# Decoder block with top-2 experts: an opening group in two halves, feed-forward tiles that start four places into the attention's drain

## The diff under test

- The opening group (batch 0, group 0) is normalised, projected, rotated and stacked in two halves of 256 tokens; the first score waits for the first half, the third step for the second. The high parts are stacked before the low part is made.
- The projection weights are loaded by group into separate tiles; one value tile of the first batch is made ahead of the first score instead of three, the others at places 0 to 11. Batch 1's inputs, the cross-attention's weights and its first context are loaded at later places.
- Groups 1 to 4 have places of their own for projection and rotation (groups 2 to 4 some places earlier), and keys in a second bank for groups 1 to 4.
- A step's weighing is issued together at its second place instead of one part at each place.
- The shared tiles begin at place 4 of the drain instead of 20, with two places of the remaining attention between the steps of a tile; the last batch's cross-attention is drawn together. The first weights are split at places 54 to 64 of the last batch, beside its last steps.

```diff
+WEIGH_HEAD = 1
-DRAINED = BATCHES * PLACES + 20
+FFN_PLACE = BATCHES * PLACES + 4
+EARLY_QUERIES = {1: (2, 2, 3, 3), 2: (-2, -2, -1, -1), 3: (-2, -2, -1, -1), 4: (45, 45, 46, 46)}
+EARLY_KEYS = {1: (4, 4, 5, 5), 2: (0, 0, 1, 1), 3: (0, 0, 1, 1), 4: (47, 47, 48, 48)}
+EARLY_RAW = {1: (4, 6), 2: (0, 2), 3: (0, 2), 4: (47, 49)}
+EARLY_SUM = {1: (6, 8), 2: (2, 4), 3: (2, 4), 4: (49, 51)}
+FIRST_VALUES = ((-1, -1, -1, -1), (0, 0, 1, 1), (7, 7, 8, 8), (10, 10, 11, 11))
...
-        G_BANK, U_BANK, HT_BANK, Y_BANK, COUNT_BANK = 0, 1, 2, 5, 7
+        G_BANK, U_BANK, HT_BANK, Y_BANK, COUNT_BANK = 0, 1, 5, 3, 7
-        SPLIT_PLACES = tuple(BATCHES * PLACES + at for at in (3, 5, 7, 9, 11, 13))
+        SPLIT_PLACES = tuple((BATCHES - 1) * PLACES + at for at in (54, 56, 58, 60, 62, 64))
-        BOTH_PLACE, COUNT_PLACE, SUM_PLACE, EXPERT_PLACE, ROW_PLACE, SLOT_PLACE = 30, 31, 32, 33, 34, 35
+        BOTH_PLACE, COUNT_PLACE, SUM_PLACE, EXPERT_PLACE, ROW_PLACE, SLOT_PLACE = 27, 28, 29, 30, 31, 32
-        TABLE_PLACE = 41
+        TABLE_PLACE = 38
...
+            def stack_high(G, i, half=0, cols=slice(0, TOKENS), done=stacked):
+                sp.wait_ge(rope_high, unit(G, i, half) + 1)
+                for j in ((0, 1), (0, 2))[i]:
+                    sp.dma_start(stacks[G % 2][i][j * HDIM:(j + 1) * HDIM, :, cols].bitcast(F32),
+                                 rope_b[i][:, cols]).then_inc(done, 16)
+            def stack_low(G, i, half=0, cols=slice(0, TOKENS), done=stacked):
+                j = (2, 1)[i]
+                sp.wait_ge(rope_done, unit(G, i, half) + 1)
+                sp.dma_start(stacks[G % 2][i][j * HDIM:(j + 1) * HDIM, :, cols].bitcast(F32),
+                             rope_a[i][:, cols]).then_inc(done, 16)
...
-                        act.wait_ge(s_mm, ALL_STEPS * GH)
+                        act.wait_ge(s_mm, (ALL_STEPS - TT) * GH)
                     high_part(0, 0, SPLIT_PLACES.index(place))
...
             def scores(n, h):
-                if i == 0 and h == 0:
+                if n == 0 and h == 0:
+                    pe.wait_ge(stacked_first, STACK)
+                if h == 0 and (i == 0 and G or n == 2):
                     pe.wait_ge(stacked, (G + 1) * STACK)
...
-                if n is not None and h <= n % TT:
-                    weigh(n, h)
+                if n is not None and h == WEIGH_HEAD:
+                    weigh(n)
...
+            for half in range(2):
+                for t in (2 * half, 2 * half + 1):
+                    if half:
+                        pe.wait_ge(norm1.copied, t - 1)
+                    turn_tile(norm1, 0, t, X_BANK + t % 2)
+                pe.wait_ge(norm1.copied, 2 * half + 2)
+                for i in range(2):
+                    pe.wait_ge(wqk_loaded[i], 16)
+                    project_qk(0, i, range(CC), FIRST_QK_BANKS[half][i], HALVES[half])
+            pe.wait_ge(wv_loaded, 16)
+            values(0, 0, range(CC), FIRST_VALUE_BANKS[0])
+            pe.wait_ge(wqk_more, (GROUPS - 1) * 2 * 16)
+            for place in range(FFN_PLACE):
+                attend(place)
             for place in range(SHARED_PLACES):
                 for half in range(2):
-                    cross(DRAINED + 2 * place + half)
+                    attend(FFN_PLACE + 2 * place + half)
...
                     if j == 0:
                         pe.wait_ge(lo_made, WC)
+                        pe.wait_ge(s_masked, ALL_STEPS * GH)
                     gate_up(shared, j, 0, range(CC // 2))
```

More of the change, by code:

```diff
@@ L108, in build, with stack_slot, group_weights @@
         assert (2 + CC + 4) * TOKENS >= 2 * CC * EDIM + NF * DIM
[L110 to L113, removed]
+        def stack_slot(slot):
+            return [sb(f"{name}{slot}", [3 * HDIM, GH, TOKENS], F32R) for name in ("qs", "ks")]
+        def group_weights(g):
+            return sb(f"wqk{g}", [P, CC, 2 * P])
+        stacks = [stack_slot(0), None]
+        wv_sb = sb("wv_sb", [P, CC, DIM])
+        wqk = [None] * GROUPS
+        wqk[3], wqk[2] = group_weights(3), group_weights(2)
         v_sb = sb("v_sb", [P, TT, DIM])
         assert WEIGH_LAG == TT
-        probs = [sb(f"probs{i}", [P, GH, (i + 1) * P]) for i in range(TT)]
+        probs = [sb(f"probs{i}", [P, GH, (i + 1) * P]) for i in range(2)]
+        mask = sb("mask", [P, TOKENS])
+        wqk[1], wqk[0] = group_weights(1), group_weights(0)
+        stacks[1] = stack_slot(1)
+        probs += [sb(f"probs{i}", [P, GH, (i + 1) * P]) for i in range(2, TT)]
         probsT = [sb(f"probsT{i}", [P, GH, (TT - 1 + i) * P]) for i in range(2)]
@@ L181, in build, with weight_slot @@
         gu_hi, d_hi, gu_lo, d_lo = [], [], [], []
-        for k in range(2):
+        def weight_slot(k):
             gu_hi.append(sb(f"gu_hi{k}", [P, 2 * CC, EDIM], F32R))
@@ L245, in build, with qk_bank, qk_places, unit @@
         S_BANK, T_BANK, O_BANK, QK_BANK, X_BANK = 0, 2, 4, 5, 6
-        FIRST_QK_BANKS = (QK_BANK, O_BANK)
-        FIRST_VALUE_BANKS = (T_BANK, T_BANK + 1, QK_BANK)
-        EARLY_VALUES = len(FIRST_VALUE_BANKS)
-        SPLIT_PLACES = tuple(BATCHES * PLACES + at for at in (3, 5, 7, 9, 11, 13))
+        HALVES = (slice(0, TOKENS // 2), slice(TOKENS // 2, TOKENS))
+        FIRST_QK_BANKS = ((QK_BANK, O_BANK), (T_BANK, T_BANK + 1))
+        FIRST_VALUE_BANKS = (T_BANK, T_BANK + 1, QK_BANK, O_BANK)
+        def qk_bank(G, i):
+            if i and G <= GROUPS:
+                return O_BANK if G == 1 else X_BANK
+            return QK_BANK
+        def qk_places(G):
+            if G <= GROUPS:
+                return EARLY_QUERIES[G], EARLY_KEYS[G]
+            return (QUERIES, KEYS) if G % GROUPS else (FIRST_QUERIES, FIRST_KEYS)
+        def unit(G, i, half=0):
+            return 2 * G + i + 2 if G else 2 * half + i
+        def value_places(b):
+            return (FIRST_VALUES, FIRST_VALUE_COPIES) if b == 0 else (VALUES, VALUE_COPIES)
+        SPLIT_PLACES = tuple((BATCHES - 1) * PLACES + at for at in (54, 56, 58, 60, 62, 64))
         CONSTS, LANE_PART = 7, 4
@@ L282, in group_start, with units_at @@
             return b * PLACES + (g - 1) * STEPS if g else (b - 1) * PLACES
-        def units_at(place, first_at, at):
-            return [(G, i) for G in range(1, ALL_GROUPS) for i, when in enumerate(at if G % GROUPS else first_at)
+        def units_at(place, early_at, first_at, at):
+            return [(G, i) for G in range(1, ALL_GROUPS)
+                    for i, when in enumerate(early_at[G] if G in early_at else at if G % GROUPS else first_at)
                     if group_start(G) + when == place]
@@ L305, in build @@
         x_more = [sem(f"x_more{b}") for b in range(1, BATCHES)]
-        WA_PARTS = ((0, P), (DIM, DIM + P), (2 * DIM, 3 * DIM), (P, DIM), (DIM + P, 2 * DIM))
-        wa_loaded = [sem(f"wa_loaded{part}") for part in range(len(WA_PARTS))]
+        wqk_loaded = [sem("wq_loaded"), sem("wk_loaded")]
+        wv_loaded = sem("wv_loaded")
+        wqk_more = sem("wqk_more")
         tables_loaded = sem("tables_loaded")
@@ L462, in _ @@
-            for i in range(2):
[L463 to L492, removed]
+            wa_v = waT.rearrange("(c p) n -> p c n", p=P)
@@ new lines, in load_group_weights @@
+            def load_group_weights(g, i, loaded):
+                col = i * DIM + g * P
+                sp.dma_start(wqk[g][:, :, i * P:(i + 1) * P], wa_v[:, :, col:col + P]).then_inc(loaded, 16)
+            for t in range(TT // 2):
+                sp.dma_start(acc[:, t, :], x_v[0][:, t, :]).then_inc(x_loaded[t], 16)
+            for i in range(2):
+                load_group_weights(0, i, wqk_loaded[i])
+            sp.dma_start(cos_sb[:], cosT).then_inc(tables_loaded, 16)
+            sp.dma_start(sin_sb[:], sinT).then_inc(tables_loaded, 16)
@@ new lines, in _ @@
+            for t in range(TT // 2, TT):
+                sp.dma_start(acc[:, t, :], x_v[0][:, t, :]).then_inc(x_loaded[t], 16)
+            sp.dma_start(wv_sb[:], wa_v[:, :, 2 * DIM:3 * DIM]).then_inc(wv_loaded, 16)
+            for g in range(1, GROUPS):
+                for i in range(2):
+                    load_group_weights(g, i, wqk_more)
+            for half, done in enumerate((stacked_first, stacked)):
+                for i in range(2):
+                    stack_high(0, i, half, HALVES[half], done)
+                    stack_low(0, i, half, HALVES[half], done)
@@ L501, in _ @@
             BEFORE_LAST = 8
-            sp.wait_ge(yT_done, BATCHES * GROUPS)
-            load_tokens(0)
+            X3_PLACE = 2 * PLACES + 18
+            FIRST_TOKENS = (BATCHES - 1) * PLACES + 56
+            WEIGHTS_PLACE = group_start(ALL_GROUPS - 1) + ROPE_SUM[1]
+            for place in range(FFN_PLACE):
+                for G, i in units_at(place, EARLY_SUM, FIRST_ROPE_SUM, ROPE_SUM):
+                    stack_high(G, i)
+                    stack_low(G, i)
+                if place == group_start(1) + EARLY_SUM[1][1]:
+                    load_x(1)
```

(172 more changed lines are left out.)

123 lines of the change are left out of this document (56 added, 67 removed).

## The program it belongs to

```python
x = x + attention(layernorm(x), w_atten, w_proj)    # 16 heads of 32, rope, causal
x = x + xattn(layernorm(x), ctx, Wq, bq, Wk, bk)    # layernorm(x) @ softmax(q k^T)^T
n = layernorm(x)
shared = (silu(n @ Ws_gate) * (n @ Ws_up)) @ Ws_down        # width 704 = 2 x 352
p, idx = top_k(softmax(n @ W_router), 2)
x = x + shared + sum_k p_k * expert[idx_k](n)       # experts of the same gated form
```

## Baseline

| | |
|---|---|
| time, median of 3 runs | 1121.15 us (1120.68 to 1123.51) |
| profiled execution, its own time | 1121.97 us |
| its span | 1120.2 us |
| TensorE matmul busy (PE) | 1032.6 us, 92% |
| VectorE busy (DVE) | 600.2 us, 54% |
| ScalarE busy (ACT) | 482.6 us, 43% |
| mean granted TensorE clock | 0.98 |
| chain that ended last: PE, DVE, DMA | 68%, 12%, 10% |

### Its profile

One profiled execution on the slowest core, in us unless ns is written; L12 is line 12 of the kernel. 1 busy time (PEld: TensorE's weight loads), 2 busy tenths in 40 slices (PEclk: granted clock), 3 DMA queues, 4 the chain that ended last, 5 costly groups with the idle time before them and its releaser, 6 DMA issues.

```text
span 1120.2 us, 17685 instructions
## 1 busy us (share of the span) xinstructions
PE 1032.6 (92%) x6000; PEld 735.6 (66%) x6000; DVE 600.2 (54%) x1592; ACT 482.6 (43%) x1265; POOL 180.6 (16%) x204
## 2 busy tenths in 40 slices
PE   6577799999999999999889999989999999999998
PEld 3243454564545555555454778888888988889997
DVE  3345556675567765566556455824444334443665
ACT  1144565564554655545564223213344334442221
POOL 2111111122011111111100000101111111112342
PEclk9878899999999999999999999999999999999999
DMA  6664444316443355404623103164442444423554
GB/s 188 129 106 57 57 58 70 48 27 74 106 57 78 36 71 119 57 28 50 135 76 102 33 19 104 39 237 141 145 149 92 149 152 152 144 83 94 181 170 159
DMA packets 66153, 111.21 MB, mean 99 GB/s; under 512 B 5984, under 2 KB 26976, under 8 KB 66080
## 3 DMA queue, kind: packets, MB, share of 16 engines
q1 hardware_dynamic: 60480, 91.92, 35.4%
q0 software_dynamic: 5600, 18.35, 5.5%
HBM read 59.66 MB, written 25.43 MB: 76 GB/s over the span
## 4 chain that ended last, share of the span: by engine, by line
PE 68%; DVE 12%; DMA 10%; issue 5%; ACT 2%; POOL 2%; SPq 1%; DVEq 0%; ACTq 0%; POOLq 0%
PE ps L1122 20%; PE ps L1132 10%; DMA ks<-rope_b 8%; PE ps L886 8%; PE ps L928 5%; PE ps L951 3%; PE ps L968 3%; PE ps L1026 3%; PE ps L905 3%; PE ps L917 3%; DVE gu_lo L1414 2%; PE ps L1140 2%; PE ps L988 1%; DMA routed_x<-xn_d,table_cur 1%; PE ps L1110 1%
## 5 line engine op out<-in xcount | busy, mean ns | idle before, releaser
L1265 DVE CUSTOM_DVE_ANT_0 probs<-ps,mask 128x128 f32<-128x128 f32 (+3 forms) x256 | 123.8, 487 | 140.0 <-PE ps L917 126.5
L677 ACT COPY probsT<-ps 128x128 f32<-128x128 f32 (+3 forms) x256 | 108.8, 425 | 192.0 <-PE ps L928 190.0
L917 PE MATMUL ps<-ks,qs 96*128 96x256 f32 (+2 forms) x256 | 149.4, 586 | 33.9 <-DMA ks<-rope_b 23.9
L669 ACT ACTIVATE probs<-probs,nb 128x128 f32<-128x128 f32 (+3 forms) x256 | 145.7, 569 | 34.0 <-DVE nb L1270 33.1
L886 PE MATMUL ps<-xnT,wa_sb 128*128 128x512 f32 x256 | 129.3, 620 | 3.6 <-DVE rope_b L1248 3.0
L928 PE MATMUL ps<-ident,probs 128*128 128x128 f32 x640 | 120.3, 288 | 0.1
L773 ACT ACTIVATE sg<-ps 128x352 f32<-128x352 f32 x69 | 32.0, 464 | 168.4 <-PE ps L1122 167.6
L917 PEld LDWEIGHTS ps<-ks,qs 96*128 96x128 f32 x256 | 50.9, 199 | 79.2 <-issue 36.6
L1541 DVE TENSOR_TENSOR hidden<-sg,ps 128x352 f32<-128x352 f32 x69 | 35.8, 519 | 122.8 <-ACT sg L773 122.8
L928 PEld LDWEIGHTS ps<-ident,probs 128*128 128x128 f32 x640 | 77.1, 144 | 33.7 <-issue 28.7
L570 POOL TENSOR_TENSOR rope_a<-rope_a,sin_sb 128x512 f32<-128x512 f32 x32 | 40.8, 1274 | 347.3 <-DVE rope_a L1247 347.3
(11 more groups left out here) (157 smaller groups left out, 1908.6 us busy)
## 6 DMA issues: line engine op xcount, KB each, us to landing
gu_raw<-in_we SPq DMA_DIRECT2D x10, 1408.0 KB
y_d<-y_sb SPq DMA_DIRECT2D x37, 256.0 KB
qs<-rope_b SPq DMA_DIRECT2D x32, 256.0 KB, 5.1
ks<-rope_b SPq DMA_DIRECT2D x32, 256.0 KB, 7.5
shared_x<-xT_d SPq DMA_DIRECT2D x32, 256.0 KB
d_raw<-in_we SPq DMA_DIRECT2D x10, 512.0 KB
qs<-rope_a SPq DMA_DIRECT2D x16, 256.0 KB, 7.2
ks<-rope_a SPq DMA_DIRECT2D x16, 256.0 KB, 8.4
```

Source lines behind the costliest of these rows:

```text
L669: nc.scalar.activation(pr, pr, ACT.Exp, bias=nb[:, n % 2, h:h + 1], scale=SCALE, accum_out=sums[:, n % 2, h:h + 1]).then_inc(exp_done, 1)
L677: nc.scalar.copy(probsT[n % 2][:, h, 0:w], ps[:, T_BANK + h % 2, 0:w]).then_inc(pT_done, 1)
L917: nc.tensor.matmul(ps[:, S_BANK + h % 2, 0:w], qs[:, G % 2, h, i * P:(i + 1) * P], ks[:, G % 2, h, 0:w], start=True, stop=True).then_inc(s ...
L1265: nc.vector.tensor_tensor_reduce(probs[n % TT][:, h, 0:w], ps[:, S_BANK + h % 2, 0:w], mask[:, TOKENS - w:], 1.0, LOWEST, ALU.add, ALU.max ...
```

## Measured

Faster: a run takes 3.4% less time than it did.

The changed kernel takes 1083.96 us (median of 4 runs, 1077.86 to 1086.29), 0.9663 of the time before (95% interval 0.9616 to 0.9709): about 37 us less. The profiled execution took 1083.22 us with a span of 1081.5 us.

A forecast was written before the change was run, and what follows sets the result against it. TensorE was taken to carry the end nearly everywhere, so only its standstill and slow running could be gained. Terms of -18 - 3 - 4 + 2 - 2 = -25 us gave 1096 us, range 1080 to 1111 us.

The forecast's parts named there:

- its 21 us: Opening: the forecast's 18 us less TensorE standstill and 3 us less slow clock, taken together.
- a burst of up to 16 weighing matmuls can delay a score: Weighing issued together: a burst can hold up a score on TensorE, counted as 1 us of loss.
- 18 us of standstill: Opening: halves bring the first score some 10 us forward, earlier rotation removes most group waits; 18 us gained.
- 3 us of slow clock: Opening stretches up to 140 us: time given away at lower granted clocks, 3 us of it won back.
- 4 us of gain: Drain: dense shared tiles between small matmuls often stretched by latency may give 4 us.
- 1 for the split: Last, widest steps: the weight split adds to VectorE and ScalarE beside them, 1 us of loss.
- 2 us for the routing table: Routing table: its three earlier places give 2 us back.
- Small matmuls stretched by latency: Drain: latency often stretches small matmuls, so dense shared tiles between them may give 4 us.
- The way to the other side: Split stalls last steps, bursts cost a quarter microsecond in 64 steps, loads delay opening stacks: about 1127 us; slower 0.06.

## Review

### Why the prediction was right, and where it was not

The forecast was 1096 us (1080 to 1111), faster at 0.90; the kernel takes 1084 us. The direction holds, and the opening's standstill went as forecast; but the largest single source of the gain had been put down as a small loss, and two other terms brought nothing. That the time lies in the range owes something to luck: the opening by itself gave about two thirds of its 21 us, the drain none of its share, and the weighing made up for both.

**The main cause of the gain.** It is the weighing issued together, and it needs the new opening for its full effect. With only the weighing put back to one part at each place, the changed kernel took 1114.4 us, 0.9922 of the time before instead of 0.9663: about 29 of the 37 us are gone, and opening and drain without it are worth only about 9 us. With only the weighing put together, the kernel before took 1107.4 us, 0.9866 of its time, 15 us less. The opening saves waiting; the weighing saves TensorE's busy time, 16.4 us of it in batches 2 to 4 in either kernel. In batch 1 it shows only in the new opening: there batch 2 begins 10.3 us earlier by it (at 136.2 instead of 146.5 us), in the old one not at all (162.7 and 160.8 us). In the old opening TensorE waited no less for the stacks (22.3 us after 20.2) and stood still as long as before, 45 us in all; it was busy for 117.3 us after 115.8, at a granted clock of 0.86 instead of 0.89. Whether the waits or the clock took up the saving is not shown.

**The step that failed: "a burst of up to 16 weighing matmuls can delay a score", put at 1 us of loss.** Weighing together is worth about 29 us in the changed kernel. The forecast held the change to be worth the time in which TensorE stands still or runs slowly, and no more; so it looked for the effect in the waits, where there was little, and took busy time as fixed. Between the first score of batch 2 and the last of batch 4 TensorE is busy for 398.3 us with single parts and 381.8 us with whole steps, for the same matmuls, with 17.6 and 17.7 us of standstill. A weighing matmul writes 32 columns of the array, the scores and transposes beside it use 128. Four such matmuls alone hold the engine for 0.35 us, sixteen in a row for 1.02 us, and they start later behind a score (0.41 us) than a full-width transpose does (0.32 us). With the weighing in two pieces to a step the kernel took 1089.8 us and its busy time lay in between, at 387.5 us. That makes 0.22 to 0.24 us for each separate piece. The Trainium skill says under TensorEngine Tiling (Array Packing), Key Properties, that a change of tiling mode drains TensorE; the busy times agree with it, by these 0.22 to 0.24 us, but no run here separates the drain from another cost of the change.

**The opening, 18 us of standstill and 3 us of slow clock.** Right in the standstill, wrong in the clock. The first score came 12.8 us earlier (25.9 us; about 10 were expected), and TensorE's waits for the key stack fell from 20.2 to 2.9 us. In the changed kernel with single parts, where the opening stands without the new weighing, the standstill up to the first score of batch 2 fell from 45.0 to 27.4 us, near the 18 us of the forecast. But batch 2 began only 14.3 us earlier, since TensorE's busy time up to there rose from 115.8 to 119.1 us: no slow clock was won back, the mean granted clock being 0.88 after 0.89. With the weighing together, too, it fell again, to 0.81 and 0.84 in the stretches from 55 to 114 us. Of the 14.3 us, 2.3 were lost again in batches 2 to 4 and 5.1 behind the last score, where the granted clock was 0.98 after 0.99, so that little of it is left in the time. With groups 2 to 4 rotated at their old places the kernel took 1088.2 us and batch 2 started 5.4 us later, so their early places carry a part of the gain; that the halves, the loads and the moved value tiles carry the rest is a difference, and no run undid them one by one.

**The drain, 4 us of gain less 1 for the split, and 2 us for the routing table.** Wrong: they gave nothing. Behind the last score both kernels take 545.8 us. Counted from there, the gate of the first shared tile comes at 26.2 us instead of 40.4, the fourth at 64.8 instead of 69.8, the sixth at 91.6 instead of 91.0: the tiles started early, then yielded the time to the cross-attention that they had moved ahead of, because TensorE had been standing still for only 4.8 of 66.5 us there. "Small matmuls stretched by latency" was the argument; whatever that costs, the overlap brought none of it into the time. With the whole drain put back the kernel took 1077.0 us, 0.9607 (0.9585 to 0.9629) of the time before, not more than the changed kernel's 0.9663 (0.9616 to 0.9709). Part of a loss is seen: the weight split beside the last steps lengthened the last 16 places by 1.6 us and a wait for the normalised block from 1.9 to 3.6 us, since VectorE makes a 1.22 us low part right ahead of it; and TensorE waited 2.8 us for the first tile's gated product, whose gate stood behind an exponential and a table load on ScalarE. With the split alone left beside the last steps and the rest of the drain put back the kernel took 1081.4 us, in between. How much the new drain costs in all stays open: the four profiled kernels with it took 544.5 to 550.9 us behind the last score, the three with the old one 541.0 to 545.8 us, the one with only the split moved 549.0 us; the ratios put the loss at about 6 us, and their intervals allow none. Behind the last score the standstill is nearly the same with the new drain and with the old one put back (23.9 and 24.4 us); what differs is busy time, 521.9 and 516.6 us, at mean granted clocks of 0.99 and 1.00. The routing table's earlier places left TensorE's waits for the first gathered rows where they were: 3.7 us before, 3.9 us after.

**The way to the other side** (split stalls, weighing bursts, loads delaying the stacks) had one part that the traces show, the split, worth some 3 us and not tens.

### What to carry to other kernels

Where an engine is over 90% busy, ask which order of the same instructions makes it busy for less: group TensorE's narrow matmuls, and compare busy time for equal work (beside the granted clock) and not only waits. Two savings can need each other, so undo each part alone before you add up terms. Starting later work early gains only the idle time that it covers, and in-order helpers (a split, a table load) can make new waits there.

### What the runs showed of the hardware

- A separate piece of 32-column matmuls between full-width ones cost TensorE 0.22 to 0.24 us of busy time, in kernels with 10, 6 and 4 pieces to a group. Going from 10 pieces to 4 took 16.4 us out of the busy time of the same three batches both in the kernel before and in the changed one.
- Much the same standstill went with different granted clocks. In the 66.5 us behind the last score TensorE stood still for 4.8 to 6.8 us in all eight kernels; the granted clock there (a mean of the two levels, 2.4 and 1.2 GHz) was 0.92 to 0.95 in the four with the new drain, which hold waits of 3.0 to 3.6 and of 2.8 us, 1.00 with the drain put back, whose longest wait was 1.9 us, but 0.97 in the kernel before and in the one with its weighing together, whose longest waits were 1.7 and 1.9 us, and 0.97 with one wait of 3.6 us. What decides it is not shown.
- Exponential and gate function side by side on ScalarE cost a table load of 1.28 us each time they alternated; the changed kernel has 6 such loads, the one with the drain put back 4. The Trainium skill, ScalarE: Activation LUTs, What ACT_TABLE_LOAD costs, gives about 1283 ns for the load and about 1380 ns for a drain; the load agrees (1283 ns), and in this trace the gate function starts 0.01 us behind the load, which itself starts 0.02 us behind the last record of the exponential, so no drain of that length is seen.
